# Second-block attention of a small vision tower: three batches share transposes and value products, through a zero-padded block of values

## The chip, the cores and the metric

The kernel runs on one core of a Trainium2 chip. Its time is the device time of one execution in microseconds (us); lower is better. A core has five engines that run side by side and hand work over by semaphores: TensorE (PE; its weight loads are shown as PEld), VectorE (DVE), ScalarE (ACT), GpSimd (POOL) and SyncE (SP, whose queue only issues DMAs here). Each engine takes its instructions strictly in the order of its own program. TensorE writes to PSUM; GpSimd and the DMAs work on SBUF.

## The reference, cut to what matters

Sixteen images become sequences of T = 38 tokens with D = 256 features. A patch embedding is followed by two blocks: a recurrent attention with a feed-forward net, and then an attention with 16 heads of 16 features, in which every query keeps only the upper half of its scores, with a mixture of experts behind it. The change lies in that second attention:

```python
q = (x @ Wq.T).reshape(B, S, H, D).transpose(0, 2, 1, 3)      # B = 16, S = 38, H = D = 16
...
scores = jnp.einsum('bhqd,bhkd->bhqk', q, k) / jnp.sqrt(jnp.asarray(D, x.dtype))
k_keep = max(1, int(S * (1.0 - SPARSITY_RATIO)))              # 19 of 38
topv = jax.lax.top_k(scores, k_keep)[0]
kth = topv[..., -1:]
thr = jnp.clip(adaptive_threshold, 0.0, 1.0)
keep = (scores >= kth) & (scores >= thr)
...
attn = jax.nn.softmax(masked, axis=-1)
out = jnp.einsum('bhqk,bhkd->bhqd', attn, v)
out = out.transpose(0, 2, 1, 3).reshape(B, S, H * D)
return out @ Wo.T + bo
```

## The kernel before, in words

The program is written out by hand for every engine, with explicit semaphores; no scheduler moves anything. Everything is float32. The stages run one after the other: embedding, recurrent scan over 38 time steps, feed-forward, the second attention, router and experts.

In the second attention the engines walk over the 16 batches n in software pipelines with two buffers (s = n % 2). For one batch:

- GpSimd multiplies the query columns of all heads by a head mask (`mask_q`), so that a product over 128 features gives scores of one head.
- TensorE forms the scores (`scores`): 16 heads x 38 queries are 608 rows, five tiles of up to 128 rows by 38 keys, in six products.
- ScalarE copies them to SBUF (`copy_scores`) and later takes exponentials (`exps`).
- VectorE finds the 19th largest score of each row in three rounds of "eight largest" and "replace" (`topk`), a chain in which each step waits for the one before it, and compares (`keep_mask`).
- GpSimd multiplies exponentials by the mask (`mask_p`). VectorE sums the rows (`sum_probs`) and inverts the sums (`invert_sums`), and GpSimd scales the probabilities (`norm_p`).
- TensorE transposes the five tiles to keys by rows (`turn_probs`), ScalarE copies 38 x 608 numbers (`copy_probs`), and TensorE multiplies, head by head, 38 x 38 probabilities by 38 x 16 values (`values`, 16 products).
- ScalarE copies the 38 x 256 result (`copy_o`), TensorE transposes it in two pieces (`turn_out`), and ScalarE puts them into `xnT` (`copy_oT`).

TensorE's program is written out: in round k it does `scores(k)`, `turn_probs(k-2)`, `values(k-3)`, `turn_out(k-4)`. The other engines run a loop of two batches at a time. The values V are computed for all tokens (`project_v`), written to DRAM (`v_dram`) in token order, and fetched back by SP batch by batch as 38 rows of 256 numbers into one of two buffers `vS` (`load_v`; the fetch of batch n waits until `values(n-2)` is done). When all 16 batches are in `xnT`, the output projection follows (L833, L834). A float32 product stands in the trace as two matrix instructions, each with its weight load; a transpose as one.

Of the kernel before, what the change touches and what calls it, by code (L numbers as in the profile page):

```python
# [41 lines left out]
ROW = HG * NV * CW  # L42

# [48 lines left out]
def pipeline_rings(eng, stages, more):  # L92

    for k in range(RING):
        for fn, lag in stages:
            if k >= lag:
                fn(k - lag, k - lag)
    with eng.Fori(1, more + NE // RING) as i:
        for u in range(RING):
            for fn, lag in stages:  # L100
                fn(i * RING + (u - lag), (u - lag) % RING)
    for k in range(max(lag for _, lag in stages)):
        for fn, lag in stages:
            if k < lag:
                fn(more * RING + (NE + k - lag), (k - lag) % RING)

# [10 lines left out]
def build(nc, a, out):  # L117
    with ExitStack() as ctx:
# [95 lines left out]
        ex, keep, pm = carve(r2, 4540, 2, 5, T), carve(r2, 4920, 2, 5, T), carve(r2, 5300, 2, 5, T)  # L214
        ptS = carve(r2, 5680, 2, NP)
        vS, oS = carve(r2, 6960, 2, D), carve(r2, 7472, 2, D)
        mx = carve(r2, 7984, 2, 5, 24)
        scS = carve(r2, 8224, 2, 5, T)
# [17 lines left out]
        nb, cthr, rinv = sb("nb", [P, 2, 5]), sb("cthr", [P, 2, 5]), sb("rinv", [P, 2, 5])  # L236
# [39 lines left out]
        def value_done(j):  # L276
# [17 lines left out]
        v_loaded = [sem("v_loaded0"), sem("v_loaded1")]  # L294
        qm_zero, qm_ready, sc_mm, sc_ready, nb_ready, keep_ready, exp_ready, pm_ready, rinv_ready, pn_ready = [
            sem(n) for n in ("qm_zero", "qm_ready", "sc_mm", "sc_ready", "nb_ready", "keep_ready", "exp_ready",
                             "pm_ready", "rinv_ready", "pn_ready")]
        top_step, sum_ready = sem("top_step"), sem("sum_ready")
# [75 lines left out]
        def _(sp):  # L374
# [89 lines left out]
            sp.wait_ge(f2_mm, NT)  # L464
            for e in range(EARLY, RING):
                load_w(e, e)
# [44 lines left out]
        def _(pe):  # L511
# [269 lines left out]
            def scores(n, s):  # L781
                pe.wait_ge(qm_ready, n + 1)
                if past(n, 2):
# [9 lines left out]
            def turn_probs(n, s):  # L793
                pe.wait_ge(pn_ready, n + 1)
                if past(n, 2):
                    pe.wait_ge(pt_ready, n - 1)
# [4 lines left out]
            def values(n, s):  # L801
                pe.wait_ge(pt_ready, n + 1)
                pe.wait_ge(v_loaded[s], (n - s) * 8 + 16)
                if past(n, 2):
                    pe.wait_ge(ot_ready, n - 1)
# [5 lines left out]
            def turn_out(n, s):  # L811
                pe.wait_ge(pv_ready, n + 1)
                for k in range(KD):
                    ins = nc.tensor.transpose(ps(6 + s, 256 + k * T, 256 + (k + 1) * T),  # L814
                                              oS[0:T, s, k * P:(k + 1) * P], ident[0:T, 0:T])
                ins.then_inc(ot_mm, 1)

            for k in range(B + 4):  # L820
                for fn, lag in ((scores, 0), (turn_probs, 2), (values, 3), (turn_out, 4)):
                    if 0 <= k - lag < B:
                        fn(k - lag, (k - lag) % 2)
                if k == 1:
                    project_v()

            pe.wait_ge(ot_ready, B)
# [87 lines left out]
        def _(act):  # L915
# [192 lines left out]
            def copy_scores(n, s):  # L1108
                act.wait_ge(sc_mm, n + 1)
                if past(n, 2):  # L1110
# [4 lines left out]
            def exps(n, s):  # L1115
                act.wait_ge(nb_ready, n + 1)
                if past(n, 2):
                    act.wait_ge(pm_ready, n - 1)
# [4 lines left out]
                if isinstance(n, int) and n == 0:  # L1123
# [3 lines left out]

            def copy_probs(n, s):
                act.wait_ge(pt_mm, n + 1)
                if past(n, 2):  # L1130
                    act.wait_ge(pv_mm, n - 1)
                fn(ptS[0:T, s, 0:NTOK], psum[0:T, (2 + 2 * s) * 512:(2 + 2 * s) * 512 + NTOK], ACT.Copy)\
                    .then_inc(pt_ready, 1)

            def copy_o(n, s):
                act.wait_ge(pv_mm, n + 1)
                if past(n, 2):
                    act.wait_ge(ot_mm, n - 1)
                fn(oS[0:T, s], ps(6 + s, 0, D, T), ACT.Copy).then_inc(pv_ready, 1)

            def copy_oT(n, s):
                act.wait_ge(ot_mm, n + 1)

                for k in range(KD):
                    flat = xnT[:].rearrange("p k n -> p (k n)")
                    dst = flat[:, bass.DynSlice(n + (B + k * (B + NP)), T, step=B)]
                    ins = fn(dst, ps(6 + s, 256 + k * T, 256 + (k + 1) * T), ACT.Copy)  # L1147
                ins.then_inc(ot_ready, 1)

            pipeline(act, [(copy_scores, 0), (exps, 0), (copy_probs, 2), (copy_o, 3), (copy_oT, 4)], B, 2, 4)  # L1150
# [46 lines left out]
        def _(dve):  # L1197
# [298 lines left out]
            def keep_mask(n, s):  # L1496
# [7 lines left out]
            def invert_sums(n, s):  # L1504
                dve.wait_ge(sum_ready, n + 1)
                v.reciprocal(rinv[:, s], rinv[:, s]).then_inc(rinv_ready, 1)

            def topk(n, s):
# [5 lines left out]
                if past(n, 1):  # L1514
                    done(0)
                    keep_mask(n - 1, 1 - s)
                else:
                    plain()
# [9 lines left out]
                sum_probs(n - 1, 1 - s) if past(n, 1) else plain()  # L1528
# [4 lines left out]
                invert_sums(n - 1, 1 - s) if past(n, 1) else plain()  # L1533
# [99 lines left out]
        def _(pool):  # L1633
# [115 lines left out]
            def mask_q(n, s):  # L1749

                if past(n, 2):
                    pool.wait_ge(sc_mm, n - 1)
                src = qT[:, :, bass.ds(n * T, T)].unsqueeze(2).broadcast_to([P, KD, HG, T])
# [4 lines left out]
            def mask_p(n, s):  # L1758
                pool.wait_ge(exp_ready, n + 1)
                pool.wait_ge(keep_ready, n + 1)  # L1760
                if past(n, 2):
                    pool.wait_ge(pt_mm, n - 1)
                g.tensor_tensor(pm[:, s], ex[:, s], keep[:, s], ALU.mult).then_inc(pm_ready, 1)  # L1763

            def norm_p(n, s):
                pool.wait_ge(rinv_ready, n + 1)
                g.tensor_tensor(pm[:, s], pm[:, s], rinv[:, s].unsqueeze(2).broadcast_to([P, 5, T]), ALU.mult)\
                    .then_inc(pn_ready, 1)

            def probs(n, s):  # L1770

                mask_p(n, s)
                if not isinstance(n, int) or n + 2 < B:
                    mask_q(n + 2, s)
                norm_p(n, s)

            mask_q(0, 0)
            mask_q(1, 1)
            pipeline(pool, [(probs, 0)], B - 2, 2, 2)
            probs(B - 2, 0)  # L1780
            probs(B - 1, 1)

# [94 lines left out]
```

## Time and profile before

| | us |
|---|---|
| median of three runs (lowest, highest) | 569.85 (569.54, 575.38) |
| the profiled execution's own time | 571.98 |
| its span, first to last instruction | 570.2 |
| second attention, first score product to output projection | 302.57 to 414.17 |
| TensorE busy / VectorE / ScalarE / GpSimd, over the span | 502.1 / 324.3 / 147.2 / 183.3 |

The profiled execution's own time is 1.8 us more than its span: that lies before the first and behind the last instruction. Times in rows are counted from the span's start. Busy shares over the whole span average very different stages; the attention is read from windows inside it. "PEclk" is the share of full speed granted to TensorE's clock: 0.50 is 1.2 GHz and 1.00 is 2.4 GHz.

### The profile page before, as it was taken

The page shows a single profiled execution, that of the slowest core. Times are in us where ns is not written, and L with a number is a line of the kernel's source. Part 1 is how long each engine was busy: PE and PEld are TensorE (multiplying, and loading weights), DVE is VectorE, ACT ScalarE, POOL GpSimd, SP SyncE. Part 2 cuts the span into 40 slices and gives each one's busy share as a digit, 9 for nine tenths or more (in the row PEclk, how much of TensorE's full clock was granted, in tenths as well). Part 3 has the DMA queues.
Part 4 walks back from the last instruction along what each step waited for, and adds up shares of the span by engine and source line. Part 5 has one row for each costly group of instructions (what it writes and reads, how often), then busy time and mean ns, then how long its engine had stood idle before and what let it go on. Part 6 is the DMA issues. An engine that isn't in the chain of part 4 may idle for free. (4 is left out here: it accounts for less than half of the span.)

```text
span 570.2 us, 8436 instructions
## 1 busy us (share of the span) xinstructions
PE 502.1 (88%) x2718; PEld 362.6 (64%) x2718; DVE 324.3 (57%) x1216; ACT 147.2 (26%) x402; POOL 183.3 (32%) x206
## 2 busy tenths in 40 slices
PE   3973888989899967899978799999998999999996
PEld 2752345546455554446836689898755659898885
DVE  0368899999999888472833867776332321101012
ACT  1123122232212132343024344434311311112110
POOL 0106575767788671000311434333110030000003
PEclk9977799999999985799978555555555799999999
DMA  8913720304030019300093000000000020079933
GB/s 256 391 45 72 226 72 1 112 1 129 1 115 19 10 25 331 111 2 0 1 358 130 10 7 7 7 9 7 7 0 0 1 70 20 28 252 312 310 118 101
DMA packets 36888, 52.34 MB, mean 92 GB/s; under 512 B 9441, under 2 KB 30379, under 8 KB 35860
## 3 DMA queue, kind: packets, MB, share of 16 engines
q1 hardware_dynamic: 36372, 50.55, 27.1%
q0 software_dynamic: 480, 1.31, 0.8%
q8 instruction: 22, 0.36, 0.3%
q14 instruction: 14, 0.11, 0.1%
HBM read 44.05 MB, written 9.90 MB: 95 GB/s over the span
## 5 line engine op out<-in xcount | busy, mean ns | idle before, releaser
L517 PE MATMUL psum<-r 128*128 128x80 f32 (+2 forms) x432 | 69.8, 319 | 0.7 <-ACT r L1092 0.7
L1719 POOL TENSOR_TENSOR sr<-r 128x512 f32<-128x512 f32 x38 | 48.8, 1284 | 44.0 <-DVE r L1357 44.0
L517 PEld LDWEIGHTS psum<-r 128*128 128x128 f32 (+1 forms) x432 | 57.0, 182 | 8.1 <-ACT r L1092 1.1
L640 PE MATMUL psum<-r,ident 128*128 128x512 f32 x76 | 43.1, 650 | 11.7 <-POOL r L1707 11.6
L1616 DVE TENSOR_TENSOR r<-r,psum 128x320 f32<-128x320 f32 x16 | 7.8, 487 | 78.4 <-ACT r L1184 78.4
L644 PE MATMUL psum<-r,ident 128*128 128x512 f32 x76 | 42.4, 641 | 10.5 <-DVE r L1344 9.9
L788 PE MATMUL psum<-r 128*128 128x38 f32 x192 | 40.5, 389 | 6.1 <-POOL r L1755 5.3
L655 PEld LDWEIGHTS psum<-sr,ident 128*128 128x128 f32 x320 | 40.1, 191 | 8.9 <-issue 7.4
L788 PEld LDWEIGHTS psum<-r 128*128 128x128 f32 x192 | 38.4, 303 | 8.0 <-POOL r L1755 6.2
L655 PE MATMUL psum<-sr,ident 128*128 128x128 f32 (+1 forms) x320 | 42.1, 277 | 0.5 <-POOL sr L1719 0.5
L1707 POOL TENSOR_TENSOR r<-r 128x512 f32<-128x512 f32 x38 | 40.1, 1058 | 0.0
L807 PEld LDWEIGHTS psum<-r 38*38 38x38 f32 x512 | 35.2, 178 | 6.7 <-issue 6.7
L807 PE MATMUL psum<-r 38*38 38x16 f32 x512 | 36.9, 224 | 0.5 <-ACT xnT L1147 0.5
L1639 POOL TENSOR_TENSOR rstd<-ve,neghalf 128x1 f32<-128x1 f32 x20 | 12.6, 632 | 74.8 <-DVE ve L1241 60.3
L640 PEld LDWEIGHTS psum<-r,ident 128*128 128x128 f32 x76 | 12.4, 195 | 37.5 <-POOL r L1707 22.9
L1798 POOL TENSOR_TENSOR cell<-neghalf 128x1 f32<-128x1 f32 x1 | 0.2, 194 | 95.2 <-DMA ys_dram<-r 95.2
L1357 DVE TENSOR_TENSOR r<-r,psum 128x512 f32<-128x512 f32 x38 | 25.9, 683 | 7.1 <-PE psum L644 6.4
L1763 POOL TENSOR_TENSOR r<-r 128x190 f32<-128x190 f32 x16 | 9.4, 586 | 56.1 <-issue 20.9
L1341 DVE TENSOR_TENSOR r<-r,psum 128x512 f32<-128x512 f32 x38 | 26.1, 687 | 2.1 <-ACT psum L996 0.2
L1350 DVE TENSOR_TENSOR r<-sa,psum 128x512 f32<-128x512 f32 x38 | 26.1, 686 | 1.3
L1344 DVE TENSOR_TENSOR r<-r,psum 128x512 f32<-128x512 f32 x38 | 25.8, 679 | 0.0
L1347 DVE TENSOR_REDUCE sa<-r 128x32 f32<-128x512 f32 x38 | 25.8, 678 | 0.0
(244 smaller groups left out, 900.9 us busy)
## 6 DMA issues: line engine op xcount, KB each, us to landing
r<-in_gate_up SPq DMA_DIRECT2D x8, 1024.0 KB, 5.2
r<-in_down SPq DMA_DIRECT2D x12, 512.0 KB, 6.7
packed_dram<-r SPq DMA_DIRECT2D x4, 768.0 KB, 3.2
r<-packed_dram SPq DMA_DIRECT2D x3, 768.0 KB, 5.0
xs_dram<-in_zero SPq DMA_DIRECT2D x16, 128.0 KB, 2.6
w1t<-in_gate_up SPq DMA_DIRECT2D x2, 1024.0 KB, 5.4
sr<-in_down SPq DMA_DIRECT2D x4, 512.0 KB, 7.4
w2t<-in_gate_up SPq DMA_DIRECT2D x2, 1024.0 KB, 7.2
```

The source lines that it names most:

```text
L517: ins = mm(dst, lhs(k), rhs(k), start=(k == 0), stop=(k == chunks - 1))
L640: mm(ps(x_bank(t), 0, ST), ident[:], kv[t % 2], start=True, stop=False)
L644: mm(ps(x_bank(t), 0, ST), ident[:], decayed[t % 2], start=False, stop=True).then_inc(x_mm, 1)
L655: ins = mm(ps(0, 0, steps * CW), ident[:], src[:, jj, 0:steps * CW], start=(jj == 0), stop=(jj == HD - 1))
L788: ins = mm(ps(s, tile * T, (tile + 1) * T), qm[:, s, at:at + P], kT[:, half * B * T + n * T:half * B * T + (n + 1) * T], start=(i == 0), s ...
L807: ins = mm(ps(6 + s, hh * HD, (hh + 1) * HD, T), ptS[0:T, s, hh * T:(hh + 1) * T], vS[0:T, s, hh * HD:(hh + 1) * HD], start=True, stop=True)
L1341: v.tensor_tensor(s4(prod), s4(before), along_i(awb(t, PA)), ALU.mult).then_inc(scan_step, 1)
L1344: v.tensor_tensor(s4(decayed[t % 2]), s4(before), along_i(awb(t, PW)), ALU.mult)\
L1350: v.tensor_tensor(s4(outer), along_j(sa[:].rearrange("p (h i) -> p h i", h=2)), along_i(awb(t, PB)), ALU.mult).then_inc(scan_step, 1)
L1357: v.tensor_tensor(after, outer, ps(x_bank(t), 0, ST), ALU.add).then_inc(s_ready, 1)
L1707: g.tensor_tensor(s4(kv[t % 2]), along_j(tcol(t, PV)), along_i(tcol(t, PK)), ALU.mult)\
L1719: g.tensor_tensor(dst, s4(state[t % 2]), along_i(tcol(t, PR)), ALU.mult).then_inc(sr_ready, 1)
```

## The change

Batches are taken in groups: batch 0 alone, then five groups of three (GB = 3, NG = 6). `mask_p` writes three batches' probabilities side by side (`pm`, 114 columns a tile), so that one transpose of five tiles serves the group and gives 114 rows (three batches' keys) by 608. The values of a group stand block-diagonally in `vS`: row b*38 + t holds batch b's token t, in the columns of batch b alone, zero elsewhere. One product per head then gives 38 queries by three batches. Each head has a 17th column of ones, so that the same product gives the row sums too; `sum_probs`, `invert_sums`, `norm_p` and `copy_o` are gone, and VectorE divides in `divide`, straight from PSUM. The zeros and ones come once from a new input, `vblank`, by a DMA behind the feed-forward. SP fetches the values of a whole group, three DMAs, into the only buffer when `values` of the group before is done; each row of 256 numbers lands as 16 pieces of 16 numbers, 17 apart. All loops over batches are written out. `mask_q(n+2)` now stands ahead of `mask_p(n)` on GpSimd.

```diff
+GB = 3
+NG = 1 + (B - 1) // GB
...
+def members(g):
+
+    return range(GB * g - GB + 1, GB * g + 1) if g else range(1)
...
             sp.wait_ge(f2_mm, NT)
+            sp.dma_start(vS[0:GB * T], a["vblank"].rearrange("p (b h c) -> p b h c", b=GB, h=NH)).then_inc(v_blank, 16)
...
-            def load_v(n, s):
-
-                if past(n, 2):
-                    sp.wait_ge(pv_mm, n - 1)
-                sp.dma_start(vS[0:T, s], v_img[n]).then_inc(v_loaded[s], 16)
-
-            pipeline(sp, [(load_v, 0)], B, 2, 2)
-
+            sp.wait_ge(v_blank, 16)
+            for g in range(NG):
+                if g >= 1:
+                    sp.wait_ge(pv_mm, g)
+                for b, n in enumerate(members(g)):
+                    sp.dma_start(vS[b * T:(b + 1) * T, b, :, 0:HD], v_img[n].rearrange("t (h c) -> t h c", h=NH))\
+                      .then_inc(v_loaded, 16)
...
+            def turn_probs(g):
+                w = len(members(g)) * T
+                pe.wait_ge(pm_ready, GB * g + 1)
+                if g >= 2:
+                    pe.wait_ge(ot_ready, g - 1)
                 for tile in range(5):
-                    ins = nc.tensor.transpose(ps(2 + 2 * s, tile * P, (tile + 1) * P, T), pm[:, s, tile], ident[:])
+                    ins = nc.tensor.transpose(ps(2 + 2 * (g % 2), tile * P, (tile + 1) * P, w),
+                                              pm[:, g % 2, tile, 0:w], ident[:])
...
+            def values(g):
+                m = len(members(g))
+                pe.wait_ge(pt_ready, g + 1)
+                pe.wait_ge(v_loaded, 16 * (GB * g + 1))
+                if g >= 1:
+                    pe.wait_ge(pv_ready, g)
                 for hh in range(NH):
-                    ins = mm(ps(6 + s, hh * HD, (hh + 1) * HD, T), ptS[0:T, s, hh * T:(hh + 1) * T],
-                             vS[0:T, s, hh * HD:(hh + 1) * HD], start=True, stop=True)
+                    at = (hh % 8) * m * (HD + 1)
+                    ins = mm(ps(6 + hh // 8, at, at + m * (HD + 1), T), ptS[0:m * T, g % 2, hh * T:(hh + 1) * T],
+                             vS[0:m * T, 0:m, hh], start=True, stop=True)
                 ins.then_inc(pv_mm, 1)
...
+            scores(0)
+            scores(1)
+            project_v()
+            scores(2)
+            for g in range(NG):
+                turn_probs(g)
+                scores(GB * g + 3)
+                values(g)
+                scores(GB * g + 4)
+                scores(GB * g + 5)
+                turn_out(g)
...
+            for n in range(B):
+                copy_scores(n)
+                if n % GB == 2:
+                    if n >= GB:
+                        copy_oT(n // GB - 1)
+                    copy_probs(n // GB)
+                exps(n)
...
-            def sum_probs(n, s):
-                dve.wait_ge(pm_ready, n + 1)
-                v.tensor_reduce(rinv[:, s], pm[:, s], X, ALU.add).then_inc(sum_ready, 1)
...
+            def divide(g):
+                m, first = len(members(g)), members(g)[0]
+                dve.wait_ge(pv_mm, g + 1)
+                if g >= 1:
+                    dve.wait_ge(ot_mm, g)
...
+                v.reciprocal(rinv[0:T, :, 0:8 * m], o[:, :, :, HD]).then_inc(rinv_ready, 1)
+                dve.wait_ge(rinv_ready, g + 1)
+                for u in range(2):
+                    ins = v.tensor_tensor(
...
-            pipeline(dve, [(topk, 0)], B, 2, 2)
+            for n in range(B):
+                topk(n)
+                if n % GB == 0 and n:
+                    divide(n // GB - 1)
             dve.wait_ge(top_step, 6 * B)
-            keep_mask(B - 1, 1)
-            sum_probs(B - 1, 1)
-            invert_sums(B - 1, 1)
+            keep_mask(B - 1)
+            divide(NG - 1)
...
+            for n in range(B):
+                mask_q(n + 2)
+                mask_p(n)
```

On TensorE, one round of before in the middle of the attention: scores (L788), transposed probabilities (L798), values (L807), transposed output (L814).

```order
L788 MATMUL psum<-r 128x38 [waits sc_ready,qm_ready]
L788 MATMUL psum<-r 128x38 x5
L798 MATMUL psum<-ident,r 38x128 [waits pt_ready,pn_ready]
L798 MATMUL psum<-ident,r 38x128 x4
L807 MATMUL psum<-r 38x16 [waits ot_ready,v_loaded1,pt_ready]
L807 MATMUL psum<-r 38x16 x15
L814 MATMUL psum<-ident,r 128x38 [waits pv_ready]
L814 MATMUL psum<-ident,r 128x38
```

One group of three batches now, to its value products (L805 scores, L816 probabilities, L828 values, L838 output):

```order
L838 MATMUL psum<-ident,r 128x38 x5
L816 MATMUL psum<-ident,r 114x128 [waits ot_ready,pm_ready]
L816 MATMUL psum<-ident,r 114x128 x4
L805 MATMUL psum<-r 128x38 [waits sc_ready,qm_ready]
L805 MATMUL psum<-r 128x38 x5
L828 MATMUL psum<-r 38x51 [waits pv_ready,v_loaded,pt_ready]
L828 MATMUL psum<-r 38x51 x15
```

The five transposes and sixteen value products stand once for three batches; the value products wait for the group's three fetches, and the scores of two more batches stand behind that wait.

On SP, the fetches of the values before (L477; the last rows are the loop over two batches):

```order
L469 DMA v_dram<-g_tok 128x256 [waits v_ready] x5
L477 DMA r<-v_dram 38x256 [waits v_out]
L477 DMA r<-v_dram 38x256
L82 UNCONDITIONAL_BRANCH
L82 ISA
L477 ISA [waits pv_mm]
L477 DMA r<-v_dram 38x256
```

And now (L493):

```order
L484 DMA v_dram<-g_tok 128x256 [waits v_ready] x5
L493 DMA r<-v_dram 38x16x16 [waits v_blank,v_out]
L493 DMA r<-v_dram 38x16x16 [waits pv_mm]
L493 DMA r<-v_dram 38x16x16 x2
L493 DMA r<-v_dram 38x16x16 [waits pv_mm]
L493 DMA r<-v_dram 38x16x16 x2
```

Each fetch has become 38 x 16 pieces, three stand behind one wait for the value products of the group before, and no fetch runs ahead of that wait.

## Rows read from the trace of the kernel before

**Rows 1.** The page's 40 slices of 14.25 us: TensorE's granted clock in tenths

```profile
PEclk9977799999999985799978555555555799999999
```

**Rows 2.** Busy time by stretch: the steady attention, and its end

```profile
core 0: us, PE busy (x) PEld busy (x) DVE busy (x) ACT busy (x) POOL busy (x), PEclk, DMA share, GB/s
319.35:402.44 83.09, 82.57 (x662) 73.65 (x662) 60.40 (x550) 35.42 (x130) 28.77 (x39) 0.50 0.02 7
402.44:414.17 11.73, 10.70 (x114) 8.96 (x114) 1.81 (x11) 3.77 (x14) 1.09 (x2) 0.50 0.03 8
```

**Rows 3.** The chain in time (start, us, what): first scores, one round, output projection

```profile
302.57 2.87 PE psum L788 x24
...
350.93 2.71 PE psum L788 x12
353.64 1.07 PE psum L798 x5
354.71 2.24 PE psum L807 x32
356.94 0.36 PE psum L814 x2
...
414.17 2.08 PE psum L833 x4
```

**Rows 4.** VectorE's timeline over one batch, to the start of the next

```profile
312.20 0.36 DVE L1497 TENSOR_TENSOR r<-r,cthr 128x190 f32<-128x190 f32 x1 [3.47 <-ACT r L1113]
...
314.17 0.35 DVE L1502 TENSOR_REDUCE rinv<-r 128x5 f32<-128x190 f32 x1
314.44 0.58 DVE L1530 MAX8 r<-r 128x8 f32<-128x38 f32 x5
315.06 0.19 DVE L1506 RECIPROCAL rinv<-rinv 128x5 f32<-128x5 f32 x1
...
317.04 0.36 DVE L1497 TENSOR_TENSOR r<-r,cthr 128x190 f32<-128x190 f32 x1 [0.15 <-DVE cthr L1543]
```

**Rows 5.** ScalarE's and GpSimd's timelines over one batch

```profile
385.54 0.33 ACT L1113 ACTIVATE r<-psum 128x190 f32<-128x190 f32 x1 [2.28 <-PE psum L788]
387.22 1.19 ACT L1120 ACTIVATE r<-r,nb 128x38 f32<-128x38 f32 x5 [1.35 <-DVE nb L1523]
388.32 0.65 ACT L1132 ACTIVATE r<-psum 38x608 f32<-38x608 f32 x1
...
386.58 0.59 POOL L1763 TENSOR_TENSOR r<-r 128x190 f32<-128x190 f32 x1 [3.19 <-PE psum L798]
387.12 1.21 POOL L1755 TENSOR_TENSOR r<-r,cst 128x608 f32<-128x608 f32 x1
```

**Rows 6.** VectorE elsewhere: products out of PSUM (busy, mean ns), a reciprocal (min/median/max)

```profile
L1616 DVE TENSOR_TENSOR r<-r,psum 128x320 f32<-128x320 f32 x16 | 7.8, 487 | 78.4 <-ACT r L1184 78.4
L1357 DVE TENSOR_TENSOR r<-r,psum 128x512 f32<-128x512 f32 x38 | 25.9, 683 | 7.1 <-PE psum L644 6.4
L1398 DVE RECIPROCAL grs<-grs x5: 239/244/246, 211.0 to 219.8; 128x16 f32<-128x16 f32 x5
```

**Rows 7.** SP's queue at the first fetch; DMA issues (count, KB, us to landing)

```profile
313.68 12.20 SPq L477 DMA_DIRECT2D r<-v_dram  x3
...
r<-v_dram SPq DMA_DIRECT2D x16, 38.0 KB
o_dram<-r SPq DMA_DIRECT2D x1, 96.0 KB, 2.0
```

**Rows 8.** Stretches in which one DMA's pieces alone move (columns as in Rows 2)

```profile
370.73:371.76 1.03, 1.03 (x7) 1.03 (x6) 0.88 (x8) 0.00 (x0) 0.00 (x0) 0.50 0.10 37
210.29:211.04 0.75, 0.00 (x0) 0.00 (x0) 0.72 (x3) 0.20 (x1) 0.75 (x2) 0.50 0.83 131
198.67:199.64 0.97, 0.97 (x5) 0.40 (x4) 0.94 (x2) 0.00 (x0) 0.40 (x1) 1.00 0.86 135
73.61:77.02 3.41, 2.62 (x9) 1.15 (x7) 3.27 (x7) 0.00 (x0) 2.43 (x3) 1.00 0.83 231
```

More of the change, by code:

```diff
@@ L105, in pipeline_rings, with group_of @@
                 fn(more * RING + (NE + k - lag), (k - lag) % RING)
+def group_of(n):
+    return (n + GB - 1) // GB, (n - 1) % GB if n else 0
+def members(g):
+    return range(GB * g - GB + 1, GB * g + 1) if g else range(1)
 def scan_groups(j, group):
@@ L213, in build @@
         without8, without16 = carve(r2, 4160, 5, T), carve(r2, 4350, 5, T)
[L214 to L218, printed above, removed]
+        ex, keep = carve(r2, 4540, 2, 5, T), carve(r2, 4920, 2, 5, T)
+        pm = carve(r2, 5300, 2, 5, GB * T)
+        ptS = carve(r2, 6440, 2, NTOK)
+        vS = carve(r2, 7656, GB, NH, HD + 1)
+        oS = carve(r2, 8472, GB, D)
+        mx = carve(r2, 9240, 2, 5, 24)
+        scS = carve(r2, 9480, 2, 5, T)
         shT = carve(r2, 0, KF, NP)
@@ L779, in project_v, with scores @@
                           lambda k: wat[:, 2, k], KD).then_inc(v_mm, 1)
-            def scores(n, s):
+            def scores(n):
+                if n >= B:
+                    return
+                s = n % 2
                 pe.wait_ge(qm_ready, n + 1)
-                if past(n, 2):
+                if n >= 2:
                     pe.wait_ge(sc_ready, n - 1)
@@ L809, in values, with turn_out @@
                 ins.then_inc(pv_mm, 1)
-            def turn_out(n, s):
-                pe.wait_ge(pv_ready, n + 1)
+            def turn_out(g):
+                m = len(members(g))
+                pe.wait_ge(pv_ready, g + 1)
                 for k in range(KD):
-                    ins = nc.tensor.transpose(ps(6 + s, 256 + k * T, 256 + (k + 1) * T),
-                                              oS[0:T, s, k * P:(k + 1) * P], ident[0:T, 0:T])
+                    for b in range(m):
+                        at = P + (k * m + b) * T
+                        ins = nc.tensor.transpose(ps(3 + 2 * (g % 2), at, at + T),
+                                                  oS[0:T, b, k * P:(k + 1) * P], ident[0:T, 0:T])
@@ L816, in turn_out @@
                 ins.then_inc(ot_mm, 1)
[L820 to L827, printed above, removed]
+            scores(0)
[9 more added lines that the diff above has]
+                turn_out(g)
@@ L828, in _ @@
+            pe.wait_ge(ot_ready, NG)
             for j in range(NT):
@@ L1122, in exps, with copy_probs, copy_oT @@
                 ins.then_inc(exp_ready, 1)
-                if isinstance(n, int) and n == 0:
+            def copy_probs(g):
+                act.wait_ge(pt_mm, g + 1)
+                if g >= 2:
+                    act.wait_ge(pv_mm, g - 1)
+                w = len(members(g)) * T
+                fn(ptS[0:w, g % 2], psum[0:w, (2 + 2 * (g % 2)) * 512:(2 + 2 * (g % 2)) * 512 + NTOK], ACT.Copy)\
+                    .then_inc(pt_ready, 1)
+            def copy_oT(g):
+                act.wait_ge(ot_mm, g + 1)
+                m, first = len(members(g)), members(g)[0]
+                for k in range(KD):
+                    at = P + k * m * T
+                    ins = fn(xnT[:, k, B:B + NTOK].rearrange("p (t b) -> p t b", b=B)[:, :, first:first + m],
+                             ps(3 + 2 * (g % 2), at, at + m * T).rearrange("p (b t) -> p t b", b=m), ACT.Copy)
+                ins.then_inc(ot_ready, 1)
+            for n in range(B):
[5 more added lines that the diff above has]
+                exps(n)
+                if n == 0:
                     for j in range(NT):
@@ L1126, in exps @@
                         fn(g_tok[:, j], ps(6 + j % 2, 0, D), ACT.Copy).then_inc(v_ready, 1)
[L1128 to L1150, printed above, removed]
+            copy_oT(NG - 2)
+            copy_probs(NG - 1)
+            copy_oT(NG - 1)
             load_table(ACT.Sigmoid)
@@ L1513, in topk @@
                 dve.wait_ge(sc_ready, n + 1)
[L1514 to L1518, printed above, removed]
+                done(0)
+                keep_mask(n - 1) if n else plain()
                 for i in range(5):
@@ L1527, in topk @@
                 done(2)
-                sum_probs(n - 1, 1 - s) if past(n, 1) else plain()
+                plain()
                 for i in range(5):
@@ L1532, in topk @@
                 done(3)
-                invert_sums(n - 1, 1 - s) if past(n, 1) else plain()
+                plain()
                 for i in range(5):
@@ L1756, in mask_q, with mask_p @@
                     .then_inc(qm_ready, 1)
-            def mask_p(n, s):
+            def mask_p(n):
+                s = n % 2
+                group, b = group_of(n)
                 pool.wait_ge(exp_ready, n + 1)
                 pool.wait_ge(keep_ready, n + 1)
[L1761 to L1781, printed above, removed]
+                if group >= 2:
+                    pool.wait_ge(pt_mm, group - 1)
+                g.tensor_tensor(pm[:, group % 2, :, b * T:(b + 1) * T], ex[:, s], keep[:, s], ALU.mult)\
+                    .then_inc(pm_ready, 1)
+            mask_q(0)
+            mask_q(1)
+            for n in range(B):
+                mask_q(n + 2)
+                mask_p(n)
             for j in range(NT):
@@ L1836 @@
     cst[:, C_HM:C_HM + HG] = np.arange(P)[:, None] // HD == np.arange(HG)
+    vblank = np.zeros((GB, T, GB, NH, HD + 1), np.float32)
+    for b in range(GB):
+        vblank[b, :, b, :, HD] = 1
     arrays = {
```

59 lines of the change are left out of this document (32 added, 27 removed).

## The prediction, written before the changed kernel was run

> **What bounds the kernel now.** I read the granted clock by slices first [rows 1]: from about 328 us to the router TensorE runs at 0.50, 1.2 GHz. The busy times of the attention [rows 2] then say which engine is full: over 83.09 us TensorE is busy for 82.57, VectorE for 60.40, ScalarE for 35.42 and GpSimd for 28.77. The chain in time [rows 3] says the same: one round of TensorE follows the next without a gap, scores 2.71, five transposes 1.07, sixteen value products (32 instructions) 2.24, two transposes 0.36, together 6.38 us for a batch. The attention runs from 302.57 to 414.17, and everything behind it starts when it ends. The reader is to see that a narrow product is not cheap: 12 score instructions of 38 columns take 226 ns each, 32 value instructions of 16 columns 70 ns each. By columns this is 1.8 ns for each of the 128 or 38 weight columns, and the transposes take 1.67 ns for each of 128 moved columns (1.07 / 5 / 128).
>
> **TensorE after.** For three batches: scores 3 x 2.71 = 8.13, unchanged. Five transposes instead of fifteen move 128 columns each as before: 1.1. The value products are the unknown shape, 114 rows by 38 weight columns with 51 columns moved. They cost at least today's 2.24, at most 32 x 0.226 = 7.2 if they were like the score products; since scores with 128 rows and values with 38 rows pay the same per weight column, rows should not count, and 51 x 1.67 = 85 ns is more than the 70 of the weights, so 2.85 with a little added. Six output transposes: 1.08. Sum 13.2 us for three batches against 19.1. The removed work on GpSimd (`norm_p`) and ScalarE (`copy_o`) was off the path; both engines stay far from full [rows 2, 5].
>
> **VectorE after.** One batch of the top-k chain takes 317.04 - 312.20 = 4.84 [rows 4]. The row sum delays the next step by 314.44 - 314.17 = 0.27, the inverse by about 0.11; a fill instruction of some 0.01 each replaces them: 4.48. `divide` is new, once a group: a reciprocal of 48 numbers (0.24 for 16; 0.25), a wait for it, two products out of PSUM of 384 columns, which between 487 ns for 320 and 683 for 512 [rows 6] are 0.55 each: 1.3 at most, 0.85 for group 0. A group takes 3 x 4.48 + 1.3 = 14.75 us, more than TensorE's 13.2. VectorE would be next. Inside a period its chain gets what it needs: exponentials end some 2.4 us after a batch's start, the copy of the next scores (0.33) follows, and the head mask of the batch after next (1.21) runs behind a 0.59 product on GpSimd [rows 5]. By this chain alone: second batch at 312.20, 15 x 4.48 = 67.2, divides 0 to 4 together 6.05, so 385.45; then a tail of keep 0.36, mask 0.8, transposes 1.1, copy 0.65, values 2.85, divide 1.3, transposes 1.08, copies 0.6 and hand-overs 0.6, that is 9.3. The projection would start at 394.8 instead of 414.17: 19.4 us gained.
>
> **The fetch of the values.** The change also closes a loop that was open. Before, a fetch ran two batches ahead. Now `values(g)`, then the fetch of group g+1 into the same buffer, then `values(g+1)` follow each other with nothing beside them. So the fetch, waited for in full, counts five times, unless a group takes 14.75 us anyway.
> A fetch of 38 rows moves at a share of 0.10 of 16 DMA engines (at 370.73) [rows 8]: 1.6 engines on average, so I read two. 0.10 x 16 x 1.03 us / 38 rows = 43 ns for a row of 1 KB. Now every row is 16 pieces of 64 bytes: 3 x 38 x 16 = 1824 pieces a group, 912 on each of two engines.
> What a 64-byte piece costs, no row shows. The nearest is the store of the scan's output, 96 KB in pieces of 128 bytes, so 768 of them: 0.83 x 16 x 0.75 / 768 = 13.0 ns of an engine's time; the larger store (at 198.67) [rows 8], 1024 pieces, gives 0.86 x 16 x 0.97 / 1024 = 13.0 too. A line through 13.0 at 128 bytes and 43 at 1024 (0.0335 ns a byte) gives 10.9 at 64: the low end. From the nearer rows, the elapsed time by piece and engine is 0.75 us / 48 = 15.6: the high end of what these rows make likely. I take 13.0, the row nearest in size, because a piece of 64 bytes saves little more. The fixed part: that store lands 2.0 us after its issue [rows 7], 0.75 of it moving, so 1.25.
> Fetch of a group: 1.25 + 912 x 0.013 = 13.1 us. With 0.1 for two hand-overs and 2.85 for the products a group takes 16.05, more than VectorE's 14.75. So the fetch is the next bound, not VectorE. Behind the waiting products on TensorE stand the scores of two more batches, for which VectorE waits; they need 5.4 us, and VectorE's 14.75 then run while the next fetch does, so that wait isn't paid twice. On ScalarE the exponentials of every third batch stand behind the copies of transposed output and probabilities; both are done some 4.3 us into the batch before, ahead of the 5.6 at which those exponentials can start, so I cost them at nothing; if the transposes came later by more, VectorE's next batch would wait.
>
> The Trainium skill, "DMA: Bandwidth & Descriptors", section "Why a DMA increments its semaphore by 16 and not by 1", says that such a DMA is spread over the largest number of engines up to 16 that divides its slowest dimension. By that rule 38 rows stay on two engines however the row is cut; were the pieces spread over 16, the fetch would be hidden and the sum that of VectorE alone.
>
> **The sum.** The first fetch is issued at 313.68 [rows 7], lands 1.25 + 304 x 0.013 = 5.2 later at 318.9, and 32 products at 70 ns end at 321.1. Five groups of 16.05 bring `values(5)` to its end at 401.35. Behind it lie divide 1.4, transposes 1.08, copies 0.6: 3.1. The projection starts at 404.4, 9.7 us before 414.17. What follows is unchanged; the clock is at 0.50 on both sides of the seam [rows 1, 2]. The profiled execution's 571.98 becomes 562.3; that execution stands 2.1 above the median 569.85, which becomes 560.1. The new input's own DMA lies behind the feed-forward, 20 us before it is needed, and costs nothing; if it were late, only the first fetch would wait.
>
> Each ns by piece moves the end by 5 x 0.912 = 4.6 us. Below 11.2 ns the fetch is hidden; at 15.1 the gain is gone. The value products at their ends of 2.24 and 7.2 us would move it by -3 and +22.
>
> **Rivals.** (A) The fetch is hidden: pieces at 10.9 ns, or more engines. Then VectorE's sum holds, 569.85 - 19.4 = 550.5. For it speaks the line through two rows; against it, that a line through sizes 128 and 1024 says little of 64.
> (B) Slower: reading DRAM in small pieces is dearer than storing. The load of 1024 pieces of 768 bytes (at 73.61) [rows 8] costs 0.83 x 16 x 3.41 / 1024 = 44 ns a piece where the line has 34.4, a factor of 1.29. On 13.0 that is 16.8 ns, a fetch of 16.6, and 560.1 + 5 x 3.5 = 577.6. It decides from 15.1 ns on. Against it: those pieces lie far apart, the new ones within one row.
> (C) Short pieces into SBUF pay like half a kilobyte: 13.0 + 384 x 0.0335 = 25.9 ns, a fetch of 24.9, 619. No row shows a 64-byte piece into SBUF; 128-byte stores at 13.0 speak against it.
> The Trainium skill, the same page, section "Specifications", asks for at least 512 bytes for line rate and says that below it the engine reads, modifies and writes. That rule speaks for (C); the 128-byte stores don't bear it out.
> (D) The change doesn't bring cheaper products: 51 columns cost like the score products, 7.2. The loop grows by 4.35, 582. Against it stands the price by column above.
>
> **Chances and range.** Forecast, pieces from 11.5 to 14.5 ns, 553 to 567: 0.45. (A) 0.2. No change, 14.5 to 16.3 ns, 567 to 575.5: 0.12. (B) 0.15. (C) 0.05. (D) 0.03. About 1% (5.7 us) is what a measurement of this kernel tells from no change. Faster by more, below 564.2, is pieces under 13.9 ns: 0.37 of the forecast and (A), 0.57. Within: 0.08 + 0.12 = 0.2. Slower: 0.23. The range goes from (A)'s 550 to 588, which takes in (B) and (D) and pieces up to 19 ns; it leaves out (C) and a little on either side.
>
> **What would show it.** In the profile after: the value products (L828) wait for the fetch in each of five groups, by about 1 to 2 us, and the time from one group's products to the next is 16 us; if it is 14.75 with VectorE without a gap, (A) holds. TensorE's attention line is no longer full, its clock still 0.50. The five groups' fetches keep two DMA engines busy for 12 us each (share about 0.12). The value products take 85 to 95 ns an instruction. The top-k chain takes 4.5 us a batch. Wrong is the forecast if the products wait for something else, if pieces cost below 11 or above 15 ns, or if the clock rises to 1.00 within the attention.

## The result, and the profile after

The changed kernel takes 549.38 us (median of four, 548.44 to 550.93), the kernel before, timed beside it, 572.62 (four, 569.54 to 577.21): a ratio of 0.959, 95% interval 0.951 to 0.967. It is faster, as forecast, but by more: 549.4 lies 10.7 us below the 560.1 forecast, and 0.6 below the lower end of the range.

| profiled execution, us | before | after |
|---|---|---|
| span | 570.2 | 547.4 |
| first score product of the second attention | 302.57 | 299.02 |
| from there to the output projection | 111.60 | 92.75 |
| from the projection to the end | 156.0 | 155.6 |

Of the 22.8 us between the spans, 18.85 are the attention. The 3.55 ahead of it are not put down to the change: up to that point the code is the same but for one transfer, and when that is issued, at 282.32 us, 2.2 of the 3.55 are there already (the issue that follows the same wait in before stands at 284.55). From 202 to 230 us the granted clock was 0.65 in this execution of before and 0.82 in that of after. In the profiles of all kernels below, which share that part, the first score stands between 297.7 and 302.9; the one at 302.9 has 0.65 in that stretch too, but two with 0.70 stand at 299.1 and 299.2, so that the clock of this stretch alone does not order them.

The granted clock by slices (after, 13.7 us a slice) and the steady part of the attention by windows (columns as in rows 2) answer [rows 1, 2]:

```profile
PEclk9977799999999997889998755555556799999999
```

```profile
324.32:382.00 57.68, 46.80 (x289) 43.43 (x288) 54.45 (x503) 20.01 (x83) 18.74 (x22) 0.50 0.09 9
```

The clock is still 0.50, 1.2 GHz, but the full engine has changed: VectorE is busy for 54.45 of 57.68 us, TensorE for 46.80, where it had been busy for 82.57 of 83.09. The chain in time, which ran on TensorE [rows 3], now runs on VectorE alone, batch after batch; here is one group, with the keep masks (L1534) that open a batch, the inverse (L1544) and the two products of a division (L1547):

```profile
337.44 0.46 DVE rinv L1544
337.92 0.07 DVE r L1547
337.98 0.41 issue
338.39 0.54 DVE r L1547
338.93 0.26 DVE r L1534
...
343.30 0.36 DVE r L1534
...
347.76 0.36 DVE r L1534
...
352.05 0.46 DVE rinv L1544
...
353.54 0.27 DVE r L1534
```

From 338.93 to 353.54 a group takes 14.61 us: 4.37, 4.46 and 4.29 for the batches and 1.49 for the division. Against [rows 4], where a batch took 4.84, the row sum and its inverse are gone. The 0.41 us of "issue" in a division are not idle: by VectorE's own instructions the first of the two products runs from 337.92 for 0.55 us. TensorE's instructions of the same group (start, busy, line, count, in brackets the idle time ahead of them and what ended it):

```profile
338.99 0.86 PE L838 MATMUL psum<-ident,r 38*128 38x38 f32 x6 [0.76 <-DVE r L1547]
339.96 1.32 PE L816 MATMUL psum<-ident,r 128*114 128x128 f32 x5
341.14 2.78 PE L805 MATMUL psum<-r 128*128 128x38 f32 x12
343.85 2.94 PE L828 MATMUL psum<-r 114*38 114x51 f32 x32
346.71 2.78 PE L805 MATMUL psum<-r 128*128 128x38 f32 x12
350.06 2.78 PE L805 MATMUL psum<-r 128*128 128x38 f32 x12 [0.57 <-POOL r L1804]
353.60 0.65 PE L838 MATMUL psum<-ident,r 38*128 38x38 f32 x4 [0.76 <-DVE r L1547]
```

TensorE waits for VectorE's division and for GpSimd's query mask, and no longer sets the pace. The value products (L828) do not wait here at all. Over the attention, TensorE's waits (line waited for, us in total, times, longest) have one for the fetch, that of batch 0:

```profile
PE psum L838 <- DVE r L1547: 10.7, 5, 6.8
PE psum L805 <- POOL r L1804: 3.3, 5, 1.1
...
PE psum L828 <- DMA r<-v_dram: 1.3, 1, 1.3
```

The fetch itself: issues on SP (ns minimum, median, maximum), and the window from the first to the last piece of one group:

```profile
L493 SPq DMA_DIRECT2D r<-v_dram x16: 227/2112/2546, 311.8 to 378.5; - x16
```

```profile
333.06:339.68 6.62, 5.31 (x27) 5.02 (x26) 6.30 (x50) 1.41 (x6) 2.11 (x3) 0.50 0.19 19
```

1824 pieces move in 6.62 us (6.6 to 7.1 in the five groups); on two engines that is 7.3 ns from piece to piece (7.2 to 7.8), not 13.0. From the end of one group's products (346.79) to the next fetch's first piece (347.68) lie 0.9 us, from the last piece of the first fetch (314.99) to its products (315.4) 0.4. So the loop of products, fetch, products takes 2.94 + 0.9 + 7.0 + 0.4 = 11.2 us and hides behind VectorE's 14.61, where the forecast had 16.05. The two rows answer to [rows 7, 8]. At the end of the attention stands what was drawn up as its tail:

```profile
383.15 0.59 POOL r L1814
...
383.79 1.33 PE psum L816 x5
385.14 0.69 ACT r L1159
...
385.87 2.95 PE psum L828 x32
388.85 0.46 DVE rinv L1544
389.33 1.02 DVE r L1547 x2
...
390.40 0.88 PE psum L838 x6
391.30 0.43 ACT xnT L1167 x2
391.77 2.07 PE psum L861 x4
```

### The profile page after: what moved, and what is told of

Its sections match the earlier page's. It is cut to its first block and busy times, and to the rows that moved or that the text cites. A ratio compares the mean times of both kernels' runs of the same rounds, so it can differ in the third digit from the quotient of the medians.

```text
span 547.4 us, 7336 instructions
## 1 busy us (share of the span) xinstructions
PE 467.7 (85%) x2348; PEld 336.2 (61%) x2348; DVE 325.7 (60%) x1232; ACT 131.6 (24%) x356; POOL 175.1 (32%) x190
## 5 line engine op out<-in xcount | busy, mean ns | idle before, releaser
L654 PE MATMUL psum<-r,ident 128*128 128x512 f32 x76 | 42.7, 644 | 11.7 <-POOL r L1753 11.6
L805 PE MATMUL psum<-r 128*128 128x38 f32 x192 | 39.7, 384 | 4.0 <-POOL r L1804 3.3
L805 PEld LDWEIGHTS psum<-r 128*128 128x128 f32 x192 | 37.8, 299 | 6.6 <-POOL r L1804 5.2
L1150 ACT ACTIVATE r<-r,nb 128x38 f32<-128x38 f32 x80 | 19.1, 314 | 45.2 <-DVE nb L1567 45.2
L1378 DVE TENSOR_TENSOR r<-r,psum 128x512 f32<-128x512 f32 x38 | 25.9, 680 | 0.0
L569 PE MATMUL psum<-r 128*128 128x256 f32 x60 | 16.9, 439 | 9.0 <-DMA r<-in_tok_cls 9.0
```

Of the source, the lines that this page charges most:

```text
L654: mm(ps(x_bank(t), 0, ST), ident[:], kv[t % 2], start=True, stop=False)
L1378: v.tensor_tensor(s4(decayed[t % 2]), s4(before), along_i(awb(t, PW)), ALU.mult)\
```

## The experiments

The theory after this reading: VectorE's chain sets the period of 14.61 us; the fetch is hidden because a piece of 64 bytes costs 7.3 ns on each of two engines; and what took TensorE off the path is the sharing by groups. The rivals: the fetch is nowhere near the bound; TensorE or the fetch is the bound behind VectorE's name; the gain is the shorter chain and the lighter side engines, not the groups. All runs change the changed kernel, are timed against the kernel before (568 to 577 us in these runs) and show the attention's length in their profile, which leaves out what varies ahead of it and behind it. Two profiles of the changed kernel itself still differ by 1.7 us there: the granted clock from 303 to 311 us was 0.69 in the first and 0.87 in the second.

| run | median us | ratio to before, 95% | attention us |
|---|---|---|---|
| after | 549.38 | 0.959 (0.951 to 0.967) | 92.8 |
| after again | 548.09 | 0.961 (0.957 to 0.965) | 91.0 |
| every fetch twice | 569.70 | 0.999 (0.995 to 1.002) | 110.4 |
| pieces of 32 bytes | 562.12 | 0.984 (0.980 to 0.988) | 103.9 |
| rows fetched as 32 + 6 | 548.60 | 0.961 (0.957 to 0.964) | 91.1 |
| groups of one batch | 582.13 | 1.021 (1.016 to 1.025) | 124.9 |
| divisions twice | 555.28 | 0.975 (0.970 to 0.979) | 97.8 |
| transposes twice | 549.70 | 0.965 (0.961 to 0.969) | 92.1 |
| order | 547.86 | 0.961 (0.957 to 0.966) | 92.2 |
| order, maximum on ScalarE | 548.58 | 0.963 (0.958 to 0.967) | 89.8 |
| order mended | 546.45 | 0.957 (0.953 to 0.961) | 88.0 |
| mended, maximum on ScalarE | 543.57 | 0.954 (0.950 to 0.959) | 87.3 |

**Every fetch twice.** The second copy goes to cells that nobody reads, and the products wait for both.

```diff
+                    for dst in (vS[:, b], vX):
+                        sp.dma_start(dst[b * T:(b + 1) * T, :, 0:HD], v_img[n]...).then_inc(v_loaded, 16)
-                pe.wait_ge(v_loaded, 16 * (GB * g + 1))
+                pe.wait_ge(v_loaded, 32 * (GB * g + 1))
```

> Every fetch of a group is made twice, the second time into cells that nobody reads; the products wait for both. Theory: VectorE sets the period of 14.6 us, and the loop of products, fetch, products is hidden at 2.94 + 0.87 + 7.0 + 0.4 = 11.2 us because the 1824 pieces of 64 bytes move in 7.0 us. With 3648 pieces the loop is 18.2 us and becomes the bound: the first products end 2.3 us later, at about 320, five loops of 18.2 and 2.9 behind them put the projection at 414 instead of 391.8, so about 571 us. Rival: the fetch was never near the bound (pieces of the second copy ride along on other engines): 549 to 552. Rival, the price of the forecast, 13.0 ns a piece and engine: a loop of 27.9 us and 620.

Measured 569.7, and the whole gain is gone. Two groups' value products on TensorE, and the fetch between them by windows:

```profile
335.50 2.91 PE L830 MATMUL psum<-r 114*38 114x51 f32 x32 [5.04 <-issue]
...
353.27 2.91 PE L830 MATMUL psum<-r 114*38 114x51 f32 x32 [5.14 <-issue]
```

```profile
339.30:352.82 13.52, 8.83 (x44) 8.53 (x43) 11.41 (x106) 5.43 (x21) 5.28 (x6) 0.50 0.19 18
```

The period is 17.77 us where 18.2 was expected, and both engines have gaps: TensorE is busy for 8.83 and VectorE for 11.41 of 13.52 us. The idle time ahead of the products names no releaser, but it ends 0.45 us after the last piece (352.82). So the loop that the prediction drew is real; it was only priced too high. The fetch has 3.4 us to spare and is the bound at twice its size.

**Pieces of 32 bytes.** Two transfers of eight features for each batch, the same bytes.

```diff
+                    for c in (0, HD // 2):
+                        sp.dma_start(vS[b * T:(b + 1) * T, b, :, c:c + HD // 2], img[:, :, c:c + HD // 2])...
```

> The same bytes in twice as many pieces, each of 32 bytes, by two transfers of eight features for each batch. If a piece is paid by its number (7.3 ns on each of two engines whatever its size), this is the loop of 18.2 us again and about 571 us, as with every fetch made twice. If it is paid by its bytes, the moving time stays near 7 us and the time at 549.

562.1 lies between the two, nearer the price by number. In the window of one fetch 3648 pieces take 12.35 us, 6.8 ns on each of two engines against 7.3 for 64 bytes, and the share is 0.17:

```profile
338.79:351.14 12.35, 8.84 (x44) 8.54 (x43) 11.63 (x103) 4.31 (x17) 4.23 (x6) 0.50 0.17 9
```

Half the size saves 0.5 ns of 7.3: at this end a piece is paid almost by its number. The period is 16.56 us (products at 335.00 and 351.56).

**Rows fetched as 32 + 6.** This asks what sets the 7.3 ns: the two engines, or the queue that issues.

```diff
+                    for lo, hi in ((0, 32), (32, T)):
+                        sp.dma_start(vS[b * T + lo:b * T + hi, b, :, 0:HD], img[lo:hi]).then_inc(v_loaded, 16)
```

> The 38 rows of a batch are fetched as 32 rows and 6 rows, two transfers in place of one. The time should stay at 549 within 1 us by either reading, since the fetch is hidden. What differs is the time from the first to the last piece of a group: if the pieces are paid on two engines, 7.3 ns each, then 512 of 608 pieces now lie on 16 engines, 32 each, and a group takes about 2 us, most of it the issues of six transfers. If the issuing queue sets the pace (3.6 ns a piece over all engines), it stays near 7 us and an issue of 32 rows still takes 1.8 us.

The time stays, 548.6. The issues on SP and the windows of two groups:

```profile
L495 SPq DMA_DIRECT2D r<-v_dram x32: 302/362/1062, 309.7 to 375.8; - x32
```

```profile
331.06:334.60 3.54, 2.98 (x15) 2.83 (x15) 3.41 (x34) 1.41 (x6) 1.76 (x2) 0.50 0.34 35
345.66:348.60 2.94, 2.38 (x12) 2.24 (x12) 2.82 (x28) 1.41 (x6) 1.76 (x2) 0.50 0.41 43
```

A group's pieces move in 2.9 to 3.5 us in place of 6.6 to 7.1. In the changed kernel the first issue of a group took 0.23 to 0.25 us and the two behind it 2.1 to 2.5; here an issue takes 0.30 us (32 rows) or 0.39 (6 rows), with one of 1.06. So the queue had been waiting for its two engines, and did not set the pace. Counts in the trace fit this: the pieces of a group come with 6 writes of 4 bytes in the changed kernel, 2 for each transfer of 38 rows, and with 66 here, which would be 16 for each transfer of 32 rows and 6 for each of 6. The rule of the Trainium skill, "DMA: Bandwidth & Descriptors", section "Why a DMA increments its semaphore by 16 and not by 1", that was weighed ahead (two engines for 38 rows, which for 32 rows makes 16), agrees with these windows and counts. The time of the kernel does not change, since the fetch was hidden.

**Groups of one batch.** Ones column, division on VectorE, unrolled loops and early query masks stay; transposes and products are shared by nobody. The copies on ScalarE and the divisions on VectorE are put in a new order to match.

```diff
-GB = 3
+GB = 1
...
+            for k in range(B + 4):
+                for fn, lag in ((scores, 0), (turn_out, 4), (turn_probs, 2), (values, 3)):
```

> The changed kernel with groups of one batch: the ones column, the division on VectorE, the unrolled loops and the early query mask stay, but transposes and value products are shared by nobody. Theory: what grouping takes off TensorE is the gain. TensorE is then full again with 2.71 + 1.07 + 2.3 + 0.36 = 6.4 us a batch, and the time is that of the kernel before, 567 to 574. Rival: the gain came from VectorE's shorter chain and the work taken off GpSimd and ScalarE: then VectorE's 4.5 and about 0.9 for a division, 5.4 us a batch, gives 5 us more than groups of three in all five groups by 16 x 5.4 - 16 x 4.9 = 8, about 557.

582.1, slower than before by 1.6 to 2.5%: the theory's side, and beyond it. The chain of one round:

```profile
344.10 0.38 PE psum L838 x2
...
344.60 0.24 ACT xnT L1162
344.84 0.14 issue
344.97 1.23 PE psum L816 x5
346.20 2.24 PE psum L828 x32
348.44 2.71 PE psum L805 x12
351.15 0.38 PE psum L838 x2
```

A round takes 7.05 us (344.10 to 351.15): TensorE's 6.56 and 0.49 of waiting for a copy on ScalarE, which the order that I gave this kernel adds. TensorE has this wait 12 times, 6.1 us in all. Without it the kernel stands at 576, by arithmetic and not by a run, against the 571 of the kernel before in the same runs; 2.9 of the 5 us between them are TensorE's longer round (16 times 6.56 against 6.38), and the rest no run takes apart. The rival's 557 falls: without groups TensorE is the full engine again and nothing is gained.

**Divisions twice.** VectorE's two products are made once more, into spare cells.

```diff
-                for u in range(2):
+                for dst, u in ((xn_tok, 0), (xn_tok, 1), (oS, 0), (oS, 1)):
```

> VectorE makes the two products of a division twice, the first time into cells that nobody reads: 1.0 us more for each group of three, about 0.5 for the group of one. Theory, VectorE's chain sets the period: all of it shows, 5 x 1.0 + 0.5 = 5.5 us, 555. Rival, TensorE or the fetch sets it: only the last group's division shows, +1.0, 550.5.

555.3, as the theory has it: from one inverse to the next, 337.96 to 353.49, the period is 15.53 us, 0.92 longer, in all groups.

**Transposes twice.** TensorE's five transposes of a group are made once more.

```diff
-                for tile in range(5):
+                for tile in (*range(5), *range(5)):
```

> TensorE makes the five transposes of a group's probabilities twice, 1.2 us more for each of six groups. Theory, VectorE's chain sets the period and TensorE has 2 us a group to spare: only the last group's show, +1.2, 550.6. Rival, TensorE is the bound behind VectorE's name: 6 x 1.2 = 7.2, 556.6.

549.7, again the theory's side. TensorE at two groups:

```profile
352.00 0.86 PE L838 MATMUL psum<-ident,r 38*128 38x38 f32 x6 [0.69 <-DVE r L1547]
352.98 2.39 PE L816 MATMUL psum<-ident,r 128*114 128x128 f32 x10
...
366.60 0.86 PE L838 MATMUL psum<-ident,r 38*128 38x38 f32 x6 [0.68 <-DVE r L1547]
```

1.07 us more of TensorE in every group, and the period is still 14.60. Together the two runs show that the second pair of products on VectorE lengthens a group by 0.92 us, nearly its full time, and that 1.07 us more on TensorE, which waits for 1.3 us in a group, lengthens it by nothing.

**Order.** VectorE had sat idle for 5.1 us ahead of its second batch.

```diff
-            scores(0)
-            scores(1)
+            for n in range(GB):
+                scores(n)
             project_v()
-            scores(2)
...
+            copy_scores(0)
+            copy_scores(1)
+            exps(0)
+            copy_v(0)
```

> Order alone. ScalarE copies the second batch's scores ahead of the exponentials and of the five copies of V, TensorE forms the third batch's scores ahead of the projection of V and the fourth's behind it, and VectorE compares the last batch's scores ahead of the fifth division. Theory: VectorE sat idle for 5.1 us ahead of its second batch, waiting for a copy that stood behind the copies of V on ScalarE, and the last mask stood 1.4 us behind a division; both come off the end: 549.4 - 5.1 - 1.4 = 543. Rival, the idle time is only moved, since the values come later by the 2 us of the third batch's scores and the groups then wait for TensorE: 547 to 549.

547.9, the rival. VectorE now runs through its first four batches without a gap, but the search of its fifth starts at 322.53, where in the second profile of the changed kernel it stands at 322.59 (first scores at 297.80 and 298.78). The idle time has moved to TensorE, whose first value products wait for the fetch of V, and the fifth batch's scores (L805) stand behind them:

```profile
316.87 2.28 PE L828 MATMUL psum<-r 38*38 38x17 f32 x32 [5.27 <-DMA r<-v_dram]
319.08 5.34 PE L805 MATMUL psum<-r 128*128 128x38 f32 x24
```

**Order, maximum on ScalarE.** The scaled row maximum (0.20 us a batch) leaves VectorE.

```diff
+                act.wait_ge(top_step, 6 * n + 1)
+                fn(nb[:, s], mx[:, s, :, 0], ACT.Copy, scale=-0.25).then_inc(nb_ready, 1)
...
-                v.tensor_scalar(nb[:, s], mx[:, s, :, 0], -0.25, None, ALU.mult).then_inc(nb_ready, 1)
+                plain()
```

> The same order, and the scaled maximum of each row (0.20 us of VectorE in every batch) is made by ScalarE; a fill of a cell stands in its place. Theory, VectorE's chain is still the bound: 16 x 0.17 = 2.7 less than with the order alone, 540. Rival, TensorE's group (8.1 + 1.3 + 2.9 + 0.9 = 13.2 us and its waits for the division) is already the bound: no change against the order alone; or the later exponentials delay the masks: up to 3 us more.

548.6 against 547.9: the times don't tell them apart. By the profile a group takes 14.30 us (inverses at 349.33 and 363.63), 0.31 less, so a batch saves 0.10 of the 0.20; a fill of 0.06 us stands in its place.

**Order mended.** What was late is moved, to tell theory and rival of the order apart.

```diff
+            scores(GB)
+            turn_probs(0)
+            scores(GB + 1)
+            values(0)
+            scores(GB + 2)
+            for g in range(1, NG):
                 turn_probs(g)
+                turn_out(g - 1)
...
-                if n % GB == 0 and n:
+                if n % GB == 0 and n > GB or n == GB + 1:
                     divide(n // GB - 1)
```

> The order of the run before, and what it still left: the scores of the fifth batch stand ahead of the first value products on TensorE, which waited 5.3 us there for the fetch, the first division stands behind the fifth batch's top-k on VectorE, and a group's transposes stand ahead of the output transposes of the group before. Theory: the idle time came back as a wait of TensorE, with VectorE's fifth batch behind it (it started at 322.26 though the fourth had ended at 317.4). Then it starts at 317.6: 4.7 us less, and some 1 us less at the end, where the last transposes no longer wait for a division: 547.9 - 5.7 = 542. Rival, TensorE cannot feed VectorE faster at the start, and the scores come late again one batch on: 546 to 549.

> The changed kernel itself, to be compared with the two beside it: 549.

By the trace it is the theory: the fifth batch's search starts at 317.63 where it had been 322.53, and the sixth, now that the first division stands behind the fifth, at 323.02 where it had been 327.00. The attention takes 88.0 us where the changed kernel beside it takes 91.0 and "order" 92.2. By the total time it is not: 546.45 lies in the rival's range and not at the theory's 542, and of the 3.0 us the total shows 1.6 (546.45 against 548.09). In the profiled execution more than that was given back behind the attention: from the projection to the end it took 160.3 us (385.7 to 546.0) where the changed kernel took 156.5 (389.8 to 546.3), and in the experts' stage the clock was lower. First this kernel, then the changed one, at the same distance behind the projection:

```profile
485.69:505.69 20.00, 17.70 (x121) 15.81 (x120) 0.99 (x3) 3.24 (x9) 0.00 (x0) 0.88 0.94 311
```

```profile
489.83:509.83 20.00, 19.72 (x152) 17.36 (x151) 1.57 (x4) 3.70 (x11) 0.00 (x0) 1.00 0.94 319
```

For 60 us ahead of these windows TensorE stood at 1.00 here and at 0.99 there, with 59.8 and 59.7 us of work. What lowered it no run settles. The order alone does not: the next run has the same order on TensorE, and took 155.0 us from the projection to the end, at 1.00 in that window. This run's six times (543.72 to 548.52) are spread wider than those of the changed kernel beside it (547.76 to 548.84).

> The same with the scaled row maximum on ScalarE. The period of a group was 14.6 us without it and 14.3 with it in the two runs before, so four to five periods give 1.4 us less: 540.5. Rival, the exponentials start later and hold up the copies of scores behind them: no change against the run without it.

With the maximum on ScalarE as well the attention is 87.3 us and the median 543.57, 4.5 below the changed kernel on the same chip; a group takes 14.30 us (inverses at 348.23 and 362.53). By the median it is the fastest of all, but one of its six executions took 1971.81 us; no trace of that one was kept, and its cause stays open. Against "order mended" the theory had 1.4 us; the attention shows 0.7 and the medians 2.9, within the spread of the two runs. The intervals of the two ratios, 0.950 to 0.959 and 0.957 to 0.965, still overlap a little.

## Why the prediction missed

**The step that failed** is the sentence "I take 13.0, the row nearest in size": the price of a 64-byte piece, and with it "Fetch of a group: 13.1 us" and "So the fetch is the next bound, not VectorE". Measured: 6.6 to 7.1 us from the first piece to the last, 7.3 ns a piece on each of two engines. The prediction had put the border at 11.2 ns (the terms of its own period, 1.25 + 0.1 + 2.85 beside the pieces, give 11.6 against VectorE's 14.75); below it rival (A) holds, and (A) is what happened. Of the miss of 10.7 us, 9.1 lie in the attention, 92.75 us where the sum had 101.8 (404.4 less 302.57); the rest lies outside it, which the change was not meant to touch. Its 550.5 is 1.1 above the measured median; from the first score to the projection it has 394.8 - 302.57 = 92.2 us, measured 92.75. That they meet so closely is in part luck: the second batch's chain began 11.3 us after the first score where (A) took 9.6, and from there the attention ran 81.5 us where (A) had 82.6. That the range ended at (A)'s own value left no room below for a start of the attention that varies by 5 us.

Two things were wrong in the price. The first is the size, which does count: the line through 128 and 1024 bytes [rows 8] had given 10.9 ns as low end, and by the same reading, share times engines times time over pieces, the changed kernel's window gives 0.19 x 16 x 6.62 / 1824 = 11.0. So the low end was the busy time of a piece. The second and larger one is that busy time is not the pace. 912 pieces of 11.0 ns are 10.0 us, and they passed in 6.62: two engines show 0.19 x 16 = 3.0 engines' worth of busy time, so on each engine one piece starts before the last one has ended. The Trainium skill, "DMA: Bandwidth & Descriptors", section "Two DMAs through the same engine are not ordered", states that descriptors of one queue on one engine start in order but are pipelined. The trace agrees: a piece lasts 11 ns, and the next on its engine starts after about 7. The prediction multiplied the one as if it were the other. That the store's pieces had come slower than their busy time (15.6 against 13.0) speaks of stores on 16 engines; why, no run shows.

**What held.** The loop that it drew, products to fetch to products with nothing beside it, is real: at twice the pieces it sets a period of 17.8 us and takes the whole gain. VectorE is the engine next to TensorE: 14.61 us for a group, predicted 14.75, with 4.46 for a batch (4.48) and 1.49 for a division (1.3). The inverse of 48 numbers out of PSUM takes 0.45 us where 0.25 was put; the two products are 0.55 and 0.54, as put. TensorE's group: 13.2 of work (14.61 less 1.4 of waits), predicted 13.2. Value products: 92 ns an instruction, predicted 85 to 95; with that (D) falls. What the loop holds beside pieces and products, 1.25 fixed and 0.1 of hand-overs, measures 0.9 + 0.4. The clock stays at 0.50. The costs set at nothing (GpSimd, the order on ScalarE, the new input) don't show: from 324 to 382 us VectorE waits for no engine.

**What fell with the price.** The value products do not wait in each group, but once, for 1.3 us, for batch 0. (B) and (C) fall: reading in small pieces is not dearer than storing. (C) had 25.9 ns a piece; 64 bytes take 7.3 and 32 bytes 6.8 here, so at this end of sizes the trace shows a price by number, at which two engines move 19 GB/s with 64 bytes and 9 with 32 (the windows' last column). The Trainium skill, "DMA: Bandwidth & Descriptors", section "Specifications", asks for 512 bytes or more for line rate, and the falling rate agrees with that.

## What to carry to other kernels

A DMA engine's busy time per piece is not its pace: the pace was less here (7.3 ns of 11.0) and more for the store (15.6 against 13.0). The pace is elapsed time over pieces, from a row where the engine is kept full, and where no such row exists both readings belong into the chances. When a change takes the fullest engine off the path, add up the next engine's chain and every loop that the change closes, and put the time at the longest; test the loop by doubling it. Before an idle gap is closed, ask which wait stands behind it: here the 5.1 us on VectorE came back as 5.3 us on TensorE.

## What the runs showed of the hardware

- Pieces of 64 and 32 bytes from DRAM to SBUF follow each other at 7.3 and 6.8 ns on each of two engines, while they last 11 and 9 ns: the share counts both where they overlap.
- Of three issues of 608 pieces each, on two engines, the first held SP's queue for 0.23 to 0.25 us and the next two for 2.1 to 2.5 each. Cut into 512 pieces on 16 engines and 96 on 6, an issue held it for 0.30 and 0.39 us.
- TensorE's clock stood at 0.50 from 324 to 382 us with the engine busy for 81% of that time; in the kernel before [rows 2] it stood there with 99%.
